# Two heads' scores from two 64-row tiles of TensorE, norms in one pass, and the residual of two attentions added by TensorE, in a chain of six attention layers

## The chip, the cores and the metric

The kernel runs on one core of a Trainium2 chip. The metric is the time of one execution on the device, in microseconds. Lower is better.

## The reference

A sequence `x` of 2 x 512 x 128 goes through four blocks, one after the other; a context of 2 x 77 x 128 gives keys and values in some of them. The first block is quantised (`_fq` rounds and clips to 8 bits); the other three are plain float32. In the order in which they are computed:

```
h1 = ln(x);  x = attn_quantised(h1, h1) + x            # a1: 16 heads of 8, keys from x
h2 = ln(x);  x = attn_quantised(h2, ctx) + x           # a2: keys from the context
h3 = ln(x);  a, g = split(h3 @ ff_w1 + b1);  x = a * gelu(g) @ ff_w2 + b2 + x     # ff0
x = ln(x + attn(x, ctx))                                # l1: 16 heads, softmax(q k / sqrt(8)) v, then Wo
h = ln(x + attn(x, x, causal=True))                     # sa: 16 heads of 8, causal, 512 keys
h = ln(h + attn(h, ctx, causal=False))                  # ca: 16 heads of 8, 77 keys
x = ln(h + relu(h @ ff_w1.T + b1) @ ff_w2.T + b2)       # ff2, its norm is ff2n
x = ln(x + attn(x, ctx, ctx, causal=True))              # l3: 8 heads of 16, no output matrix
```

`ln(y)` is `(y - mean) / std * gamma + beta` over the 128 features of a row. Nothing else couples the rows of the sequence but the attentions, and the two batches are independent.

## The kernel before, in words

Rows lie on the 128 partitions: a batch is four tiles of 128 rows (QT = 4). The whole kernel is a graph of steps (`Plan`), each with an engine, a cost, its predecessors and the PSUM place that it takes. A list scheduler in the file, with hand-searched numbers (`BONUS`, `STEP_BONUS`), puts every step into the order of its engine; at run time each engine works through its own fixed order and waits on semaphores. PSUM has six places: `P0` and `P1` are pairs of banks, `H0` and `H1` are single banks that together make a third pair, `MB` is a single bank, and `PV` is the bank of the weighted sums. A step asks for a "pair" or for a "bank". Where the planner sees a hole in TensorE's order, it puts in matmuls whose result nobody reads (`fill`, L1041), which keep that engine busy.

About the first 185 us are a1 and a2, which the change leaves nearly alone. The rest is the float part. Its attentions need float32 accuracy from bfloat16 matmuls, so each of q and k is split into three bfloat16 parts (`high`, `low`, `middle`, `lower`), and a matmul with a selector matrix (`select`, L1230, 32 rows of contraction) stacks six products of the parts of one head of 8 features into 48 rows. Two heads lie in one stack of 112 rows, one from row 0, one from row 64. `lay` copies a stack out of PSUM, queries into `BIG` (named QS in the code), keys into `KS`. The queries are stored as head pairs, but the keys one head at a time: in a head's column of KS the rows of the other head are zero, so a matmul over all 112 rows gives the scores of one head alone. It takes two copies (64 and 48 rows) to lay a stack of keys.

One group is four heads of one batch. For each group, in this order: `rows` (L1257) computes scores with queries on the partitions, `row_max` on VectorE takes their maxima, `shift` and `shift_turn` transpose these, `shift_take` and a DMA (`shift_stack`) put them into two more rows of the query stack, and `tile` (L1289, 116 rows) computes the scores again with keys on the partitions and the maximum already subtracted. `tile_exp` on ScalarE (L1783) takes the exponential, `sum` (L1308) multiplies by the values into PV, `group` copies, `return` transposes back and `divided` divides by the sum. In sa a causal mask is added by a matmul of the identity with `MASK`, one of 128 columns per head (L1261, L1292). Query tile c of sa has (c + 1) x 128 columns of `rows`, key tile k has 512 - 128k columns of `tile`.

After an attention, `turn` and `take` transpose the result, `out` (L1158) multiplies it with Wo into PSUM, and `add` on VectorE (L1507) adds it to the residual X. A norm is `stats` (L1363), `root` on GpSimd (L1823), and two passes over the rows on VectorE: `center` (L1395), which subtracts the mean and multiplies by gamma and doesn't need the root, and `final` (L1413), which multiplies by 1/std and adds beta. The next layer transposes X and ScalarE copies it out (`take`, L1669).

Of the kernel before, what the change touches and what calls it, by code (L numbers as in the profile page):

```python
# [28 lines left out]
P = 128  # L29
# [18 lines left out]
SHIFT_ROW = 112  # L48
# [11 lines left out]
        "L1_bq", "L1_bk", "L3_bq", "L3_bk"]  # L60
# [74 lines left out]
for L_ in FLOAT_LAYERS:  # L135
    L_.row_steps = ([(0, 0)] if L_.self_attention else []) + [(c, p) for c in range(L_.self_attention, L_.chunks)
                                                             for p in range(2)]
    L_.lays = {w: [(hf, s) for hf in range(2) for s in range(2 if w == "q" or L_.self_attention else 1)] for w in "qk"}
    L_.half = (lambda i: i // 2) if L_.H == H0 else (lambda i: i)
    L_.tile_steps = [(k, p) for k in range(L_.key_tiles) for p in range(2) if (k, p) != (3, 1)]  # L140
# [18 lines left out]
    ('', 'a2', 1): -17, ('', 'a2_o', 0): -600, ('', 'a2_o', 1): 786, ('', 'ca', 0): -1319, ('', 'ca', 1): 1258,  # L159
    ('', 'ca_o', 0): 2859, ('', 'ca_o', 1): 336, ('', 'ca_x', 0): 532, ('', 'ca_x', 1): -831, ('', 'ff0', 0): 462,  # L160
# [5 lines left out]
    ('', 'sa', 0): -1433, ('', 'sa', 1): -754, ('', 'sa_o', 0): -1101, ('', 'sa_o', 1): -1011, ('', 'sa_x', 0): -130,  # L166
# [148 lines left out]
class Plan:  # L315
# [47 lines left out]
    def quantised(self):  # L363
        for part, (cost, landing) in enumerate(((0.94, 2.5), (4.6, 2.3), (1.4, 6.5), (1.4, 17.0), (5.0, 20.0))):
            self.step("SP", ("load", part), 0, cost, [("load", part - 1)] if part else [], landing=landing)
        for b in range(B):
            self.step("POOL", ("clear", b), b, 2.6, [])
# [305 lines left out]
def build(nc, book, x, ctx_t, weights, ff1, ff2, ff2b, cols, bias_cols, rows, deltas, ident_c, ident_b,  # L673
          ident_h, masks_c, head_mask_c, ones_c, selectors, zeros_c, v_c, out):
    with ExitStack() as ctx:
# [186 lines left out]
        def column_of(L, h):  # L862

            return h // 2 if L.H == H0 else h
# [1072 lines left out]
```

## Time and profile before

| | |
|---|---|
| time, median of 3 runs | 484.59 us (483.88 to 485.59) |
| the profiled execution | 483.71 us, of which 481.9 us from the first to the last instruction |
| mean granted TensorE clock | 0.976 of full speed |
| TensorE matmul busy | 415.3 us, 86% |
| VectorE busy | 389.0 us, 81% |
| ScalarE busy | 335.6 us, 70% |
| GpSimd busy | 180.4 us, 37% |

Engines: PE is TensorE, PEld its weight loads, DVE VectorE, ACT ScalarE, POOL GpSimd, SP the engine that issues DMAs. A row of the timeline has a start, a duration, the engine, the line of the kernel and the shapes. For a matmul, `116*128 116x512` means 116 rows of contraction, 128 columns of weights and 512 columns streamed. Matmuls are pipelined, so what one of them costs is the distance from its start to the next start, not its duration. A float32 matmul is recorded as two instructions. A wait row says who waited for whom.

### The profile page before, as it was taken

How to read it: one execution, taken by the hardware profiler on the slowest of the kernel's cores; microseconds unless marked ns; L12 is line 12 of the kernel's file. 1: busy time of each engine (PE TensorE's matmuls, PEld its weight loads, DVE VectorE, ACT ScalarE, POOL GpSimd, SP SyncE). 2: the span in 40 equal slices, each digit the busy share in tenths (PEclk: the TensorE clock that was granted, in tenths of full speed). 3: DMA queues.
4: the chain of work that ended last, by engine and by line, in shares of the span. 5: the costliest groups of instructions: out<-in, count | busy, mean ns of one | idle time of the engine just before them, and what ended most of it. 6: DMA issues, size and time to landing. Idle time of an engine off the chain costs nothing.

```text
span 481.9 us, 11805 instructions
## 1 busy us (share of the span) xinstructions
PE 415.3 (86%) x4187; PEld 265.0 (55%) x4209; DVE 389.0 (81%) x894; ACT 335.6 (70%) x852; POOL 180.4 (37%) x337
## 2 busy tenths in 40 slices
PE   5977777878778788898998989999999999998893
PEld 3645444555555666475645455656756636475551
DVE  6799999999999868658367799988882768697675
ACT  1797998988899999814687716686668596712471
POOL 7288888778887788811000000000010000121000
PEclk9999999999998989998999999989999999999997
DMA  7809501000000000000000000000000000000001
GB/s 232 354 14 285 127 2 59 2 2 2 1 1 3 1 2 2 1 1 1 4 2 3 2 2 3 2 2 2 1 4 3 3 2 4 2 0 1 4 3 44
DMA packets 6834, 14.29 MB, mean 30 GB/s; under 512 B 1956, under 2 KB 5108, under 8 KB 6260
## 3 DMA queue, kind: packets, MB, share of 16 engines
q1 hardware_dynamic: 6776, 13.54, 8.7%
q8 instruction: 34, 0.56, 0.5%
q14 instruction: 24, 0.20, 0.1%
HBM read 12.50 MB, written 0.52 MB: 27 GB/s over the span
## 4 chain that ended last, share of the span: by engine, by line
PE 44%; DVE 21%; ACT 13%; issue 12%; POOL 8%; DMA 1%; POOLq 0%; DVEq 0%; ACTq 0%
PE PVb L1308 7%; ACT EB L1706 6%; POOL SCRATCH L1864 6%; DVE MX L1453 5%; PE PAIR L1289 5%; PE PAIR L1257 5%; PE PAIR L1230 4%; DVE SCRATCH L1488 3%; PE PAIR L1174 2%; DVE NM L1599 2%; PE PAIR L1125 2%; PE PAIR L1172 2%; PE MBb L1187 2%; DVE NM L1596 2%; ACT SCRATCH L1783 2%
## 5 line engine op out<-in xcount | busy, mean ns | idle before, releaser
L1864 POOL TENSOR_SCALAR SCRATCH<-EB,RW 128x512 f16<-128x512 f32 (+1 forms) x224 | 122.7, 548 | 18.1 <-POOL RW L1851 0.2
L1706 ACT ACTIVATE EB<-PAIR,NM 128x512 f32<-128x512 f32 (+1 forms) x256 | 126.2, 508 | 3.1 <-ACT NM L1694 0.3
L1823 POOL TENSOR_TENSOR RS<-VE,HALF 128x4 f32<-128x4 f32 x16 | 18.6, 1164 | 248.1 <-DVE VE L1373 134.0
L1453 DVE TENSOR_REDUCE MX<-PAIR 128x2 f32<-128x1024 f32 x64 | 77.7, 1215 | 2.7 <-PE PAIR L1104 2.0
L1125 PE MATMUL PAIR<-IDH,SCRATCH 128*128 128x128 f16 (+1 forms) x640 | 49.6, 224 | 12.6 <-POOL SCRATCH L1864 6.3
L1488 DVE TENSOR_SCALAR SCRATCH<-PAIR 128x1024 bf16<-128x1024 f16 (+1 forms) x80 | 53.8, 679 | 4.5 <-PE PAIR L1125 3.9
L1706 ACT ACTIVATION_READ_ACCUMULATOR EB<-PAIR,NM 128x1 f32 x256 | 52.5, 205 | 0.0
L1125 PEld LDWEIGHTS PAIR<-IDH,SCRATCH 128*128 128x128 f16 (+1 forms) x640 | 38.9, 104 | 22.6 <-POOL SCRATCH L1864 16.6
L1289 PE MATMUL PAIR<-BIG,KS 116*77 116x512 bf16 (+4 forms) x178 | 47.1, 348 | 3.8 <-ACT EB L1783 1.3
L1104 PE MATMUL PAIR<-BIG,SCRATCH 128*128 128x512 bf16 x106 | 38.9, 390 | 9.8 <-ACT EB L1706 6.7
L1257 PE MATMUL PAIR<-KS,BIG 112*128 112x77 bf16 (+4 forms) x412 | 41.8, 233 | 2.3 <-DVE NM L1596 0.8
L1599 DVE TENSOR_REDUCE NM<-PAIR 128x8 f32<-128x616 f32 x40 | 30.5, 795 | 15.4 <-PE PAIR L1257 15.0
L1596 DVE TENSOR_REDUCE NM<-PAIR 128x2 f32<-128x1024 f32 (+2 forms) x40 | 39.0, 1007 | 4.4 <-PE PAIR L1261 3.8
L1783 ACT ACTIVATE EB<-PAIR 77x1024 f32<-77x1024 f32 (+3 forms) x43 | 37.2, 919 | 5.2 <-PE PAIR L1292 3.7
L1783 ACT ACTIVATE SCRATCH<-PAIR 77x1024 f32<-77x1024 f32 (+3 forms) x42 | 36.4, 924 | 6.0 <-PE PAIR L1292 3.3
L1041 PE MATMUL PAIR<-MASK,IDB 128*128 128x256 bf16 x239 | 33.5, 282 | 4.9 <-DMA MASK<-in_masks_c 4.9
L1230 PE MATMUL PAIR<-PARTS,BIG 32*112 32x512 bf16 (+1 forms) x384 | 34.6, 329 | 3.2 <-ACT BIG L1746 1.2
L1257 PEld LDWEIGHTS PAIR<-KS,BIG 112*128 112x128 bf16 x412 | 24.2, 101 | 16.8 <-issue 4.8
L1694 ACT ACTIVATE NM<-MX,QSc 128x2 f32<-128x2 f32 (+1 forms) x80 | 24.1, 301 | 13.0 <-DVE MX L1453 11.7
L1746 ACT CAST BIG<-PAIR 112x1024 bf16<-112x1024 f32 x24 | 23.5, 1018 | 12.8 <-PE PAIR L1230 12.7
L1144 PE MATMUL PVb<-SCRATCH 128*128 128x8 bf16 x512 | 22.3, 168 | 10.8 <-DVE SCRATCH L1488 10.6
L1789 ACT COPY OP<-PVb 128x512 f32<-128x512 f32 x28 | 16.3, 584 | 21.3 <-PE PVb L1308 21.2
(156 smaller groups left out, 828.7 us busy)
## 6 DMA issues: line engine op xcount, KB each, us to landing
BIG<-in_zeros_c SPq DMA_DIRECT2D x1, 2048.0 KB, 12.5
V<-in_v_c SPq DMA_DIRECT2D x1, 2048.0 KB
BIG<-in_zeros_c SPq DMA_DIRECT2D x1, 1792.0 KB, 7.7
Rrows<-in_rows SPq DMA_DIRECT2D x1, 1024.0 KB, 15.6
W<-in_weights SPq DMA_DIRECT2D x1, 960.0 KB
BIG<-in_selectors SPq DMA_DIRECT2D x1, 672.0 KB, 3.8
SCRATCH<-in_zeros_c SPq DMA_DIRECT2D x1, 616.0 KB, 13.6
X<-in_x SPq DMA_DIRECT2D x2, 256.0 KB, 3.2
```

Of the source, the lines that this page charges most:

```text
L1104: ins = pe.matmul(pair_of(("scores", g))[:, i, :], q, KBD[:, b, heads[i], :], start=True, stop=True)
L1125: last = pe.transpose(th[0:L.key_rows, m * P:(m + 1) * P], PQ[:, g % NR, i, j * width:(j + 1) * width], IDH[:, :])
L1230: last = pe.matmul(banks[0:SHIFT_ROW, m, at:at + n], selector(L, w, slot, part)[rows], PARTS[rows, i, part, 0:n], start=(part == 0), stop= ...
L1257: last = pe.matmul(out, QS[0:SHIFT_ROW, b, column_of(L, h), t * P:(t + 1) * P], KS[0:SHIFT_ROW, b, h, 0:n], start=True, stop=not masked)
L1289: last = pe.matmul(out, KS[0:r, b, h, k * P:k * P + kn], QS[0:r, b, column_of(L, h), lo:SEQ], start=True, stop=not L.causal)
L1453: ins = dve.tensor_reduce(MX[:, g % NR, 0:2], banks[:, :, :], AX_X, ALU.max)
L1488: dve.tensor_scalar(PT[0:kn, g % 2, :], half_of(("ptrans", g))[0:kn].bitcast(F16), ROUND_HALF + 255.0, ROUND_HALF, ALU.min, ALU.subtract). ...
L1596: ins = dve.tensor_reduce(NM[:, b, i % 2, heads, c], src[:, :, 0:(c + 1) * P], AX_X, ALU.max, negate=True)
L1599: ins = dve.tensor_reduce(NM[:, b, i % 2, heads, :], pair_of(key)[:, :, 0:QT * CTX].rearrange("p m (t c) -> p m t c", t=QT), AX_X, ALU.max ...
L1706: ins = act.activation(E[:, r, bank, at:at + L.keys], banks[:, bank, at:at + L.keys], ACT.Exp, bias=NM0[:, r, i:i + 1], scale=Scalar.scale ...
L1783: act.activation(dst, src, ACT.Exp, scale=L.scale).then_inc(*tile_exp_ready.tick((name, b, i, k, p)))
L1864: ins = pool.tensor_scalar(PQ[:, r, bank, at:at + L.keys], E[:, r, bank, at:at + L.keys], RW[:, r, i:i + 1], ROUND_HALF, ALU.mult, ALU.add)
```

## The change

1. **Keys as head pairs.** KS now holds two heads per column, as the queries do. `rows` and `tile` take one head from rows 0 to 47 (49 with the shift) and the other from row 64 on, so each matmul contracts over at most 64 rows; the two heads of a pair write to two banks. A matmul of at most 64 rows that starts at row 0 or 64 is built as a 64-row tile of TensorE, as one of 32 rows (`select`) is built as a 32-row tile. l3, whose heads have 16 features, keeps one head at a time. Laying a stack of keys is one copy, with an added column that puts the ones for the shift in (before, they were loaded once by a DMA).
2. **Masks.** In sa one mask matmul serves both heads of a bank where a step holds four heads, and all masks of a step come after its scores.
3. **Steps of sa.** Query tiles 0 and 1 and key tiles 2 and 3 are one step for four heads. Every step of `rows` and `tile` now takes a pair; before, these narrower ones took a single bank.
4. **Norms.** For l1, sa, ca and ff2n `center` is gone: VectorE makes one pass, (x - mean) / std, into N. Gamma and beta are applied by ScalarE's copy after the transpose (`take`). Where the normed rows are a residual (ca, ff2n), GpSimd applies them too (`gain`).
5. **Residual.** For sa and ca, `out` adds the residual itself: ahead of each matmul with Wo one of the transposed rows with the identity. ScalarE then copies the sum to X (`add`), and VectorE no longer adds.
6. **The rest.** `shift_stack` is two DMAs per group instead of one (one instead of two in l3). Two memsets of KS are gone. The table of numbers is a new one, so the order of steps differs from the end of a1 on.

The core of the diff:

```diff
-    L_.row_steps = ([(0, 0)] if L_.self_attention else []) + [(c, p) for c in range(L_.self_attention, L_.chunks)
-                                                             for p in range(2)]
+    L_.row_steps = [(0, 0), (1, 0), (2, 0), (2, 1), (3, 0), (3, 1)] if L_.self_attention else [(0, 0), (0, 1)]
-    L_.tile_steps = [(k, p) for k in range(L_.key_tiles) for p in range(2) if (k, p) != (3, 1)]
+    L_.tile_steps = [(k, p) for k in range(L_.key_tiles) for p in range(2) if (k, p) not in ((2, 1), (3, 1))]
...
+        def rows_of(L, h, shifted):
+
+            if L is L3:
+                return slice(0, STACK_ROWS if shifted else BLOCKS * L.dh)
+            at = 64 * (h % 2)
+            return slice(at, at + BLOCKS * L.dh + (SHIFT_PARTS if shifted else 0))
...
                 for t in range(QT):
-                    last = pe.matmul(bank[:, t * P:(t + 1) * P], OT[:, b, t * P:(t + 1) * P], weight(LAYERS[name].w[3]),
-                                     start=True, stop=True)
+                    if name in TURNED_BACK:
+                        pe.matmul(bank[:, t * P:(t + 1) * P], HT[:, b, t * P:(t + 1) * P], IDF[:, :], start=True, stop=False)
+                    last = pe.matmul(bank[:, t * P:(t + 1) * P], taken_rows(name, b)[:, t * P:(t + 1) * P], weight(LAYERS[name].w[3]),
+                                     start=name not in TURNED_BACK, stop=True)
...
+                if L.self_attention:
+                    each = range(2) if c < 2 else (p,)
+                    for at, q in enumerate(each):
+                        for m in range(2):
+                            h = GROUP * i + 2 * q + m
+                            r, column = rows_of(L, h, False), column_of(L, h)
+                            pe.matmul(banks[:, m, at * n:(at + 1) * n], QS[r, b, column, c * P:(c + 1) * P],
+                                      KS[r, b, column, 0:n], start=(at == 0), stop=False, skip_group_check=True)
+                    last = Tensor.mask(banks, len(each), n, c * P, 0, P)
...
+            def mask(banks, heads, n, at, kind, rows):
+
+                pe = nc.tensor
+                for m in range(2):
+                    out = banks[0:rows, m, 0:heads * n].rearrange("p (q c) -> p q c", q=heads)[:, :, at:at + P]
+                    last = pe.matmul(out, IDB[:, 0:rows], MASK[:, 2 * kind:2 * kind + heads, :], start=False,
+                                     stop=True, skip_group_check=True)
+                return last
```

TensorE in sa, where the projection (`HT,W` 128x512) of batch 1's queries or keys falls between scores. Scores are `KS,BIG` (rows) and `BIG,KS` (tile), masks `MASK,IDB`. Before:

```order
L1257 MATMUL PAIR<-KS,BIG 128x256
L1261 MATMUL PAIR<-MASK,IDB 128x128
L1078 MATMUL MBb<-HT,W 128x512
L1289 MATMUL PAIR<-BIG,KS 128x384
L1292 MATMUL PAIR<-MASK,IDB 128x128
L1289 MATMUL PAIR<-BIG,KS 128x384
L1292 MATMUL PAIR<-MASK,IDB 128x128
L1201 MATMUL PAIR<-HT,W 128x512
L1204 MATMUL PAIR<-W,HT 128x128 x4
```

And now:

```order
L1091 MATMUL MBb<-HT,W 128x512
L1270 MATMUL PAIR<-KS,BIG 128x512 x2
L1290 MATMUL PAIR<-MASK,IDB 128x128 x2
L1216 MATMUL PAIR<-HT,W 128x512
L1219 MATMUL PAIR<-W,HT 128x128 x4
L1270 MATMUL PAIR<-KS,BIG 128x128 x4
L1290 MATMUL PAIR<-MASK,IDB 128x256 x2
L1339 MATMUL PVb<-EB,V 32x512 x4
```

A score of one head and its mask alternated, all with the full array of 128 rows; now the scores of two or four heads (64-row tiles) stand together, and their masks (128 rows) behind them.

TensorE at the end of ca, batch 1, where scores (`BIG,KS` 77x512), sums (`PVb`), returns (`IDF,OP`) and a select of l3's keys (`PARTS,BIG`) take turns. Before:

```order
L1289 MATMUL PAIR<-BIG,KS 77x512 x4
L1308 MATMUL PVb<-SCRATCH,V 32x512 x4
L1289 MATMUL PAIR<-BIG,KS 77x512 x4
L1230 MATMUL PAIR<-PARTS,BIG 112x77 x12
L1320 MATMUL MBb<-IDF,OP 128x128 x4
L1308 MATMUL PVb<-SCRATCH,V 32x512 x4
```

And now:

```order
L1245 MATMUL PAIR<-PARTS,BIG 114x77 x12
L1339 MATMUL PVb<-SCRATCH,V 32x512 x4
L1318 MATMUL PAIR<-BIG,KS 77x512 x6
L1351 MATMUL MBb<-IDF,OP 128x128 x4
L1339 MATMUL PVb<-SCRATCH,V 32x512 x4
L1245 MATMUL PAIR<-PARTS,BIG 114x77 x12
```

The kinds take turns as before, but the 77x512 scores are of 64 rows now, so that they differ in the tile's shape from the returns beside them too.

VectorE around the norm of ca, batch 0. Before:

```order
L1507 TENSOR_TENSOR X<-X,MBb 128x512
L1363 BN_STATS ST<-X 128x6 x4
L1367 BN_AGGR MV<-ST 128x2 x4
L1373 TENSOR_SCALAR VE<-MV 128x4
L1395 SCALAR_TENSOR_TENSOR N<-X,MV,Rrows 128x128 x4
L1408 TENSOR_SCALAR VE<-RS 128x4
L1410 RECIPROCAL RS<-VE 128x4
L1413 SCALAR_TENSOR_TENSOR X<-N,RS,Rrows 128x128 x4
```

And now:

```order
L1397 BN_STATS ST<-X 128x6 x4
L1401 BN_AGGR MV<-ST 128x2 x4
L1407 TENSOR_SCALAR VE<-MV 128x4
L1664 RECIPROCAL RD<-MBb 128x16
L1669 TENSOR_TENSOR N<-MBb,RD 128x4x32
L1441 TENSOR_SCALAR VE<-RS 128x4
L1443 RECIPROCAL RS<-VE 128x4
L1422 TENSOR_SCALAR N<-X,MV,RS 128x128 x4
```

The addition ahead of the statistics and the first pass over the rows (L1395) are gone from VectorE; a division of another group stands where the pass stood.

## Rows read from the trace of the kernel before

**Rows 1.** The page's part 2: 40 slices of the span.

```profile
PE   5977777878778788898998989999999999998893
DVE  6799999999999868658367799988882768697675
```

**Rows 2.** Stretches of the span (us), busy us and instructions of each engine.

```profile
12.00:185.00 173.00, 137.83 (x1615) 93.49 (x1638) 160.17 (x316) 153.15 (x535) 136.18 (x264) 0.97 0.19 60
260.00:320.00 60.00, 56.49 (x480) 31.54 (x477) 53.20 (x97) 36.70 (x51) 1.68 (x2) 0.99 0.01 2
320.00:350.00 30.00, 30.00 (x316) 21.16 (x318) 24.96 (x36) 19.94 (x29) 0.00 (x0) 0.96 0.01 2
350.00:425.00 75.00, 72.10 (x742) 42.07 (x742) 50.78 (x154) 54.01 (x82) 5.38 (x4) 1.00 0.01 3
425.00:455.00 30.00, 27.05 (x245) 18.51 (x245) 25.88 (x82) 7.54 (x11) 5.54 (x4) 1.00 0.01 1
```

**Rows 3.** The chain that ended last, in time: start, us, what.

```profile
273.27 1.22 DVE KS L1560
274.50 1.24 DVE KS L1560
...
288.76 1.00 ACT KS L1746
...
427.25 1.10 DVE N L1395 x4
...
445.07 1.13 DVE N L1395 x4
```

**Rows 4.** Timeline of TensorE's matmuls in sa.

```profile
362.61 0.22 PE L1292 MATMUL PAIR<-MASK,IDB 128*128 128x128 bf16 x1
362.67 0.38 PE L1289 MATMUL PAIR<-BIG,KS 116*128 116x512 bf16 x1
362.89 0.22 PE L1292 MATMUL PAIR<-MASK,IDB 128*128 128x128 bf16 x1
363.04 0.85 PE L1230 MATMUL PAIR<-PARTS,BIG 32*112 32x512 bf16 x6
363.82 0.28 PE L1289 MATMUL MBb<-BIG,KS 116*128 116x256 bf16 x1
363.94 0.22 PE L1292 MATMUL MBb<-MASK,IDB 128*128 128x128 bf16 x1
```

**Rows 5.** Timeline of TensorE's matmuls in ca.

```profile
406.41 0.45 PE L1257 MATMUL PAIR<-KS,BIG 112*128 112x77 bf16 x8
406.69 1.03 PE L1289 MATMUL PAIR<-BIG,KS 116*77 116x512 bf16 x4
407.56 1.05 PE L1158 MATMUL MBb<-W,HT 128*128 128x128 f32 x8
408.45 0.39 PE L1273 MATMUL PAIR<-IDB,SP 128*80 128x128 bf16 x4
...
411.85 0.50 PE L1230 MATMUL PAIR<-PARTS,BIG 32*112 32x77 bf16 x12
412.28 0.65 PE L1320 MATMUL MBb<-IDF,OP 128*128 128x128 f32 x4
```

**Rows 6.** VectorE, ScalarE, GpSimd from 185 us: busy us, mean ns, idle before.

```profile
L1395 DVE SCALAR_TENSOR_TENSOR N<-X,MV,Rrows 128x128 f32<-128x128 f32 x40 | 11.3, 345 | 0.1
L1596 DVE TENSOR_REDUCE NM<-PAIR 128x2 f32<-128x1024 f32 x16 | 19.1, 1219 | 1.6 <-PE PAIR L1261 1.6
L1669 ACT COPY HT<-PAIR 128x512 f32<-128x512 f32 x10 | 5.9, 590 | 15.4 <-PE PAIR L1058 15.3
L1666 ACT ACTIVATE HT<-MBb,C 128x512 f32<-128x512 f32 x2 | 1.6, 794 | 1.1 <-PE MBb L1058 1.1
L1837 POOL TENSOR_TENSOR X<-X,Rrows 128x512 f32<-128x512 f32 x4 | 5.1, 1268 | 10.2 <-PE PAIR L1058 5.5 <-PE MBb L1058 3.3 <-DVE N L1384 1.2
```

**Rows 7.** Waits from 190 us: who for whom, us in total, times, longest.

```profile
PEld PAIR L1289 <- DMA BIG<-MT: 2.4, 3, 1.0
```

More of the change, by code:

```diff
@@ L357, in output @@
         self.take_rows(L.name + "_o", b, after)
-        self.step("PE", ("out", L.name, b), b, 0.90, [("take", L.name + "_o", b)], take="bank")
-        self.step("DVE", ("add", L.name, b), b, 0.72, [("out", L.name, b), bias and ("bias", bias, b)],
-                  give=("out", L.name, b))
+        turned_back = L in (SA, CA)
+        self.step("PE", ("out", L.name, b), b, 1.75 if turned_back else 0.90, [("take", L.name + "_o", b)], take="bank")
+        self.step("ACT" if turned_back else "DVE", ("add", L.name, b), b, 0.62 if turned_back else 0.72,
+                  [("out", L.name, b), bias and ("bias", bias, b)], give=("out", L.name, b))
     def quantised(self):
@@ L365, in quantised @@
             self.step("SP", ("load", part), 0, cost, [("load", part - 1)] if part else [], landing=landing)
-        for b in range(B):
-            self.step("POOL", ("clear", b), b, 2.6, [])
-        self.steps["load", 4]["after"] += [("clear", b) for b in range(B)]
         self.step("SP", ("load", 5), 0, 0.6, [("scores", BASE["a1", 0] + len(A1.units) - 1)], landing=6.0)
@@ L439, in mlp @@
         if not gated:
-            self.take_rows("ff2_x", b, [("final", "ca", b)])
-            self.step("POOL", ("bias", "ff2", b), b, 1.28, [("turn", "ff2_x", b)])
+            self.take_rows("ff2_x", b, [("final", "ca", b)], 0.72)
+            self.step("POOL", ("bias", "ff2", b), b, 1.28, [("gain", "ca", b)])
         rows = ("take", "ln3" if gated else "ff2_x", b)
@@ L522, in group @@
                 after.append(("sum", L.name, b, left))
-            self.step("PE", ("tile",) + e + (k, p), b, heads * (n + (P if L.causal else 0)) / 2380, after,
-                      take="bank" if sa and k >= 2 else "pair")
+            self.step("PE", ("tile",) + e + (k, p), b, (heads * (n / 4760 + P / 2380) + 0.08 if sa else 0.28 if L is CA or L is L1 else heads * (n + P) / 2380), after,
+                      take="pair")
             self.step("ACT", ("tile_exp",) + e + (k, p), b, 0.10 + 0.00082 * n * heads, [("tile",) + e + (k, p)],
@@ L531, in group @@
         self.step("PE", ("return",) + e, b, 0.45, [("group",) + e], take="bank")
[L532 removed]
+        self.step("DVE", ("divided",) + e, b, 0.68 if L is L3 else 0.55, [("return",) + e, L is L3 and ("gain", "ff2n", b)], give=("return",) + e)
     def float_layers(self):
@@ L1263, in rows @@
-                last.then_inc(*row_scores_ready.tick((name, b, i, c, p)))
+                banks, n = pair_of(key), (c + 1) * P if L.self_attention else CTX
+                if L.self_attention:
[7 more added lines that the diff above has]
+                    last = Tensor.mask(banks, len(each), n, c * P, 0, P)
+                else:
+                    for t in range(QT):
+                        for m in range(2):
+                            h = GROUP * i + 2 * p + m
+                            r, column = rows_of(L, h, False), column_of(L, h)
+                            masked, out = L.causal and t == 0, banks[:, m, t * n:(t + 1) * n]
+                            last = pe.matmul(out, QS[r, b, column, t * P:(t + 1) * P], KS[r, b, column, 0:n],
+                                             start=True, stop=not masked)
+                            if masked:
+                                last = pe.matmul(out, IDB[:, :], MASK[:, 0, 0:n], start=False, stop=True)
@@ L1837, in bias, with gain @@
                 pool.tensor_tensor(X[:, ts, :], X[:, ts, :], b_row, ALU.add).then_inc(*bias_added.tick((name, b)))
+            def gain(name, b):
+                pool, ts, (gamma, beta) = nc.gpsimd, tiles_of(b), GAIN_OF[name]
+                pool.wait_ge(*rows_normalised.at((name, b)))
+                pool.tensor_tensor(X[:, ts, :], N[:, ts, :], row(gamma, QT), ALU.mult).then_inc(
+                    *gain_applied.tick((name, b)))
+                pool.wait_ge(*gain_applied.last())
+                pool.tensor_tensor(X[:, ts, :], X[:, ts, :], row(beta, QT), ALU.add).then_inc(
+                    *residual_ready.tick((name, b)))
             def factor(g):
```

288 lines of the change are left out of this document (147 added, 141 removed), and 268 rows, old and new, of tables (BONUS, STEP_BONUS).

## The prediction

> **What bounds the kernel now.** I read the slices first [rows 1]: VectorE is at 90% or more for most of the first 185 us, where a1 and a2 run, and TensorE takes over from about 250 us. The stretches say it in numbers [rows 2]. From 12 to 185 us VectorE is busy for 160.2 of 173 us. From 320 to 350 us TensorE is busy all 30 us, from 350 to 425 us for 72.1 of 75. Between 260 and 320 us both are nearly full (56.5 and 53.2 of 60), so there each of them waits for the other in turn. From 425 to 455 us it is again both (27.1 and 25.9 of 30), in the last norms, and part of TensorE's work there is fill that nobody reads. The chain then shows what ends the waits in the parts that the change touches [rows 3]: the copies that lay keys, and the first pass of a norm. It holds six such copies of keys, four on VectorE (273.27, 274.50 and a like pair at 315.85) and two on ScalarE (288.76 and a second behind it), and two passes of L1395.
>
> **What a score costs now.** A matmul's price is the distance to the next start [rows 4]. 512 columns take 0.22 us (362.67 to 362.89), 256 take 0.12 (363.82 to 363.94), 128 columns of mask 0.06 (362.61 to 362.67). So `rows` of a group of four heads of sa, 1,280 columns a head, take 4 x 0.55 = 2.2 us, their 16 masks 0.95, together 3.15 us; `tile` is the same again.
>
> **What a pair costs.** No matmul of 64 rows stands in the trace; those of 32 rows do (L1230), two at a time. Six of them with 512 columns, three pairs, start at 363.04, and the next kind starts at 363.82: 0.78 us. One after the other they would need 1.3. So a pair costs about what one of its matmuls costs, and I take that for 64 rows.
>
> **What a change of shape costs.** The mask at 362.89 should be followed after 0.06 us; the 32-row tiles start after 0.15. Behind them, 0.78 us is 3 x 0.22 plus 0.12. So each change of the tile's shape, in either direction, costs about 0.09 us [rows 4]; the rest of the 0.12 is some 0.03 for a second pair right behind a first. The Trainium skill (TensorEngine Tiling (Array Packing), Key Properties) says that a change of tiling mode drains TensorE. By that rule, which speaks against this change, the trace agrees: 0.09 us each time. The page gives no price. An estimate from another page of the Trainium skill (TensorE: Matmul & The Clock Gate, Part 2: What happens when you issue a matmul), which puts the drain at about 128 cycles, would be 0.05 us at 2.4 GHz; with it, the sum below would be some 9 us lower.
>
> **TensorE's sum.** In both orders I counted where neighbouring matmuls differ in shape: 106 places before, 330 now, so 224 more, x 0.09 = +20.2 us. 192 of them are those of sa: eight groups, six steps of `rows` and six of `tile`, each entered and each left for its masks. Against them:
> - sa's scores, 8 groups x 2 x 2.2 us = 35.2, are halved: -17.6. Masks: 16 of 0.06 become 4 of 0.12 and 8 of 0.06, nothing worth naming (-0.4 in all).
> - `tile` of l1 and ca: 64 matmuls of 512 columns, 0.22 each (four in 0.87 us, 406.69 to 407.56 [rows 5]); half of 14.0 is -7.0.
> - `rows` of l1 and ca: 256 matmuls of 77 columns at 0.035 us (eight in 0.28 us from 406.41). Pairs of 77 columns in L1230 took 0.43 us for six (411.85 to 412.28), less 0.09 for the shape, 0.056 a pair: 9.0 becomes 7.2, -1.8.
> - The extra 0.03 of a second pair, in about 64 steps: +2.0.
> - `out` of sa and ca: `out` now takes 0.89 us (407.56 to 408.45) and does as much work again with the identity; four of them, +3.6.
>
> The sum is 20.2 - 17.6 - 0.4 - 7.0 - 1.8 + 2.0 + 3.6 = -1.0 us. The pairing is worth next to nothing on TensorE: what the pairs give back, the changes of shape take. In sa a group's `rows` cost 3.15 before and 1.1 + 0.92 + 12 x 0.09 = 3.10 us after.
>
> **VectorE and ScalarE.** Eight norms lose a pass of 40 rows' worth 11.3 us over ten norms, 1.13 each [rows 6]: -9.0 us. Laying keys in one copy takes away four of 1.24 us, -5.0 [rows 3], and four of 308 instead of 1,024 columns, by that share 0.37 each, -1.5. Four additions go to ScalarE, and eight maxima of 1,024 elements replace sixteen of 512, which I estimate at -4 together. VectorE loses some 20 us. Only what lies on the chain counts: the second copies of three pairs, 1.24 + 1.24 + 1.0 = -3.5 us; the two passes, 1.10 + 1.13 = -2.2 [rows 3]. ScalarE's `take` with gamma and beta costs 0.79 instead of 0.59 us [rows 6]; twice on the last path, +0.4. In the first 185 us, which VectorE bounds, the two layings of l1's keys lose such a copy of 0.37 us each: -0.8. `shift_stack` issues two DMAs per group now; TensorE waited for its one three times, 2.4 us in all [rows 7], so the second costs between 0 and as much again, and I take +0.5. GpSimd's `gain` (two passes of 1.27 us each, as `bias` makes one, L1837 [rows 6]) lies beside ff2's matmuls, and nothing in the path waits for it; without that cover it would cost 2.5 us per batch. Where VectorE waits for ScalarE's new `add` (ahead of `stats`), a maximum is queued behind it; one copy replaces one addition of the same length, so I price it at nothing, at worst 0.6 us four times.
>
> **The sum against the profiled execution:** 483.71 - 1.0 - 3.5 - 2.2 + 0.4 - 0.8 + 0.5 = 477.1 us. That execution lies 0.9 us under the median of the runs shown, so the forecast is **478 us**. About 0.3% (1.5 us) is what a measurement of this kernel can tell from no change.
>
> **The rivals.**
> - *The sum holds.* 478, with 472 to 483 as its own range: from the relief of VectorE doing more between 260 and 320 us, where TensorE is idle for 3.5 us and waits inside its busy time too, to half of the chain's savings being taken back by the next wait. Chance 0.50.
> - *A change of shape between 64 and 128 rows is cheaper than between 32 and 128.* Nothing in the trace shows it; the bound from below is nothing. At half the price TensorE loses 224 x 0.045 = 10.1 us more, nearly all of it where it is full: 468. The page's estimate gives 469. Chance 0.12.
> - *VectorE's 20 us count for more than the chain shows,* since removing a wait moves the chain to one that is also relieved, and the new order uses it: another 8 us, 470. For it: both engines alternate as bounds from 260 to 320 us. Against: from 320 to 425 us VectorE has 29 us of slack already. Chance 0.10.
> - *No change.* The gains in the chain are given back at the next engine, as TensorE's work is the same and it is full for 105 us [rows 2]: 483 to 486. Chance 0.11.
> - *Slower: places in PSUM.* Every one of sa's 12 steps per group now takes a pair, and there are three pairs; before it was 8 pairs and 6 single banks. A pair is held for the step (0.52), the reader (1.22, L1596) and the landings, about 2.0 us: 12 x 2.0 / 3 = 8.0 us per group. TensorE's own work per group is 2 x 3.10 plus the sum, the turns and the returns (about 3.1, an estimate from their columns), 9.3 us. From a hold of 2.3 us on, the places decide; at 2.6 us, with a reader that is 0.6 us late, a group takes 10.4, eight of them +9: 487 us. The Trainium skill (TensorEngine Tiling (Array Packing), PSUM Bottleneck) warns that evacuation may become the bound behind tiled matmuls. This trace cannot show it. That pairs of 64 rows do not overlap at all would also end here (17.6 us more, 495), but the pairs of 32 rows speak against it. Chance 0.17.
>
> **How the numbers follow.** Faster: 0.50 + 0.12 + 0.10 = 0.72, with nearly all of the first case; I say 0.71. Same 0.12, slower 0.17. The range goes from 467, where a cheap change of shape ends, to 486.5, which holds no change and the beginning of the slower case.
>
> **What would show it.** In the new profile: pairs of L1270 and L1318 that start within 0.01 us of each other, and 0.15 instead of 0.06 us from a mask to the next score; TensorE busy within 5 us of before, without fill; VectorE about 20 us less busy; KS copies once per stack; no L1395 but l3's; waits of TensorE's sa scores for L1596's and L1783's successors no longer than before. The prediction is wrong if the shape's change costs another price for 64 rows, if TensorE waits for pairs of banks in sa, or if the new order's gain or loss is larger than all of these terms.

## The result, and the profile after

The changed kernel takes 496.92 us (median of 5 runs, 488.30 to 497.82), the kernel before on the same chip 483.88 (483.24 to 485.59): a ratio of 1.0133 [1.0085, 1.0181]. In eleven runs of two sessions it took 488.3 to 505.4 us. The forecast was 478, its range ended at 486.5: it was wrong, on the other side of no change. A ratio in this document leaves out runs that took over 1.5% longer than the fastest of the same kernel, so two medians can lie further apart than the ratio says.

The page of the profiled execution after (494.34 us, span 492.1): busy time of each engine, then slices of the span. PEclk is the granted clock in tenths, 5 being the lower level of 1.2 GHz and 9 or more the upper, 2.4.

```profile
PE 421.6 (86%) x4155; PEld 247.1 (50%) x4155; DVE 371.0 (75%) x842; ACT 333.5 (68%) x840; POOL 182.4 (37%) x343
...
PE   5877777988778877989899989999999889998892
...
DVE  4899999999998778575376899686733755477757
...
PEclk9999999899999899998999999999999875999897
```

The row of the kernel before had 8 or 9 in each slice but the last, a 7. The stretches that answer to [rows 2], with the granted clock as the number behind the engines, then shorter stretches from 384 us on:

```profile
12.00:185.00 173.00, 139.20 (x1634) 92.50 (x1632) 158.96 (x313) 152.97 (x536) 136.81 (x264) 0.98 0.16 59
...
350.00:425.00 75.00, 70.03 (x698) 36.18 (x694) 42.21 (x124) 50.26 (x72) 3.02 (x3) 0.86 0.01 2
...
425.00:455.00 30.00, 27.67 (x203) 18.41 (x200) 20.53 (x63) 8.96 (x15) 12.17 (x10) 1.00 0.00 1
```

```profile
384.00:386.00 2.00, 1.67 (x38) 1.27 (x36) 1.85 (x12) 1.51 (x3) 0.00 (x0) 1.00 0.00 0
386.00:388.00 2.00, 1.00 (x28) 0.69 (x23) 1.93 (x6) 0.52 (x1) 1.01 (x1) 1.00 0.05 14
388.00:390.00 2.00, 1.54 (x10) 0.68 (x10) 2.00 (x5) 1.59 (x2) 0.00 (x0) 1.00 0.01 2
```

```profile
388.00:394.00 6.00, 5.54 (x30) 1.78 (x30) 3.28 (x8) 4.78 (x6) 0.00 (x0) 0.67 0.00 1
394.00:400.00 6.00, 6.00 (x40) 2.51 (x34) 2.65 (x7) 2.53 (x5) 0.00 (x0) 0.50 0.01 3
400.00:406.00 6.00, 4.24 (x50) 2.03 (x44) 3.97 (x6) 4.81 (x6) 0.00 (x0) 0.98 0.00 0
406.00:412.00 6.00, 5.93 (x66) 2.56 (x66) 4.86 (x12) 3.64 (x6) 0.00 (x0) 0.59 0.02 4
412.00:418.00 6.00, 6.00 (x36) 4.37 (x32) 2.41 (x11) 3.13 (x6) 0.00 (x0) 0.56 0.01 3
```

TensorE is busy for 4.2 of the 6 us from 384 to 390, between sa's last norm and ca; then its clock falls to the lower level for some 10 us, recovers in a pause, and falls again. The chain shows the price: one and the same `sum` of ca takes 1.87 us there, and 0.99 later.

```profile
390.76 2.00 PE MBb L1091 x2
...
396.01 1.87 PE PVb L1339 x8
...
427.43 0.99 PE PVb L1339 x8
```

What the forecast said of single matmuls came true. TensorE in sa, as in [rows 4]: a pair of 512 columns and its masks.

```profile
361.42 0.39 PE L1318 MATMUL PAIR<-BIG,KS 50*128 50x512 bf16 x2
361.74 0.28 PE L1290 MATMUL PAIR<-MASK,IDB 128*128 128x128 bf16 x2
361.96 0.34 PE L1318 MATMUL PAIR<-BIG,KS 50*128 50x384 bf16 x2
362.23 0.28 PE L1290 MATMUL PAIR<-MASK,IDB 128*128 128x128 bf16 x2
```

The pair takes 0.32 us to the next start, 0.22 for one matmul and 0.10 for the change of shape; two masks take 0.22, twice 0.06 and 0.10. Such a step is 0.54 us long. The planner's code has `heads * (n / 4760 + P / 2380) + 0.08` for it, 0.40 us.

The groups on VectorE that answer to [rows 6], of the whole span, and the waits for the shift rows ([rows 7]):

```profile
L1422 DVE TENSOR_SCALAR N<-X,MV,RS 128x128 f32<-128x128 f32 x56 | 16.1, 350 | 1.4 <-POOL RS L1871 1.1
L1599 DVE TENSOR_SCALAR KS<-PAIR,C 114x308 bf16<-114x308 f32 (+1 forms) x10 | 8.3, 834 | 8.8 <-PE PAIR L1245 5.0 <-issue 3.8
```

```profile
PEld PAIR L1318 <- DMA BIG<-MT: 4.1, 5, 1.3
```

### The profile page after: what moved, and what is told of

It reads as the page before. It is cut to its first block, busy times and chain, and to the rows that moved or that the text cites. A ratio compares the mean times of both kernels' runs of the same rounds, so it can differ in the third digit from the quotient of the medians.

```text
span 492.1 us, 11663 instructions
## 1 busy us (share of the span) xinstructions
PE 421.6 (86%) x4155; PEld 247.1 (50%) x4155; DVE 371.0 (75%) x842; ACT 333.5 (68%) x840; POOL 182.4 (37%) x343
## 4 chain that ended last, share of the span: by engine, by line
PE 42%; DVE 22%; ACT 13%; issue 11%; POOL 8%; DMA 3%; SPq 0%; POOLq 0%; DVEq 0%; ACTq 0%
PE PVb L1339 7%; POOL SCRATCH L1922 7%; DVE MX L1489 6%; ACT EB L1758 5%; PE PAIR L1318 4%; PE PAIR L1290 4%; PE PAIR L1245 3%; DVE SCRATCH L1524 3%; PE PAIR L1189 2%; ACT EB L1836 2%; DMA BIG<-SCRATCH 2%; PE PAIR L1270 2%; ACT SCRATCH L1836 2%; PE MBb L1351 2%; PE PAIR L1187 2%
## 5 line engine op out<-in xcount | busy, mean ns | idle before, releaser
L1117 PE MATMUL PAIR<-BIG,SCRATCH 128*128 128x512 bf16 x128 | 44.3, 386 | 6.5 <-ACT EB L1758 3.0
L1836 ACT ACTIVATE EB<-PAIR 77x1024 f32<-77x1024 f32 (+3 forms) x44 | 40.0, 939 | 6.4 <-PE PAIR L1290 3.5
L1836 ACT ACTIVATE SCRATCH<-PAIR 77x1024 f32<-77x1024 f32 (+3 forms) x44 | 39.1, 946 | 5.2 <-PE PAIR L1318 2.6
L1635 DVE TENSOR_REDUCE NM<-PAIR 128x2 f32<-128x1024 f32 (+1 forms) x32 | 33.7, 1086 | 7.6 <-PE PAIR L1290 7.5
L1318 PE MATMUL PAIR<-BIG,KS 50*77 50x512 bf16 (+5 forms) x208 | 34.3, 345 | 4.3 <-DVE NM L1638 1.3
L1245 PE MATMUL PAIR<-PARTS,BIG 32*114 32x512 bf16 (+1 forms) x384 | 34.0, 333 | 4.2 <-ACT BIG L1799 1.1
L1799 ACT CAST BIG<-PAIR 114x1024 bf16<-114x1024 f32 x24 | 23.8, 1013 | 15.1 <-PE PAIR L1245 14.9
L1053 PE MATMUL PAIR<-MASK,IDB 128*128 128x256 bf16 x208 | 29.6, 282 | 5.1 <-DMA MASK<-in_masks_c 5.1
L1290 PE MATMUL PAIR<-MASK,IDB 128*128 128x128 bf16 (+1 forms) x192 | 30.8, 242 | 0.0
L1157 PEld LDWEIGHTS PVb<-SCRATCH 128*128 128x128 bf16 x512 | 18.2, 97 | 24.6 <-DVE SCRATCH L1524 23.7
```

Of the source, the lines that this page charges most:

```text
L1117: ins = pe.matmul(pair_of(("scores", g))[:, i, :], q, KBD[:, b, heads[i], :], start=True, stop=True)
L1157: last = pe.matmul(o, ptv[:, c:c + P], VI[:, b, j, h * DH0:(h + 1) * DH0], start=(j == 0), stop=(j == QT - 1))
L1245: last = pe.matmul(banks[0:STACK_ROWS, m, at:at + n], selector(L, w, slot, part)[rows], PARTS[rows, i, part, 0:n], start=(part == 0), stop ...
L1290: last = pe.matmul(out, IDB[:, 0:rows], MASK[:, 2 * kind:2 * kind + heads, :], start=False, stop=True, skip_group_check=True)
L1318: last = pe.matmul(out, KS[r, b, column, k * P:k * P + kn], QS[r, b, column, lo:SEQ], start=(at == 0), stop=not L.causal, skip_group_check ...
L1836: act.activation(dst, src, ACT.Exp, scale=L.scale).then_inc(*tile_exp_ready.tick((name, b, i, k, p)))
```

## The experiments

Times are medians; the kernel before took 484.2 to 485.2 us (its median) in these sessions, and each ratio is against its runs of the same session.

| run | us | ratio [95%] | mean clock of its runs |
|---|---|---|---|
| after_again | 497.1 | 1.0207 [1.0149, 1.0266] | 0.927 to 0.972 |
| fill_ca | 488.9 | 1.0080 [1.0047, 1.0113] | 0.961 to 0.986 |
| masks64 | 488.2 | 1.0062 [1.0035, 1.0088] | 0.948 to 0.969 |
| fullrows | 487.3 | 1.0057 [1.0035, 1.0080] | 0.979 to 0.994 |
| masks64_fill | 483.0 | 0.9932 [0.9886, 0.9978] | 0.967 to 0.991 |
| norm_twice | 499.0 | 1.0311 [1.0263, 1.0359] | 0.950 to 0.964 |
| keys_twice | 501.0 | 1.0305 [1.0245, 1.0364] | 0.942 to 0.962 |
| full_ca | 489.9 | 1.0105 [1.0061, 1.0149] | 0.969 to 0.984 |
| before_one_pass | 482.5 | 0.9964 [0.9944, 0.9983] | 0.976 to 0.990 |
| before_one_copy | 480.3 | 0.9900 [0.9862, 0.9938] | 0.979 to 0.993 |
| no_identity | 489.3 | 1.0053 [1.0014, 1.0092] | 0.961 to 0.981 |
| masks64_full_fill | 479.6 | 0.9901 [0.9869, 0.9934] | 0.984 to 0.993 |
| before_both | 478.0 | 0.9866 [0.9851, 0.9881] | 0.982 to 0.988 |
| after_full_fill | 486.4 | 1.0039 [1.0025, 1.0052] | 0.983 to 0.994 |
| after_reordered | 479.7 | 0.9902 [0.9879, 0.9926] | 0.973 to 0.989 |
| masks64_reordered | 473.1 | 0.9770 [0.9753, 0.9786] | 0.988 to 0.992 |
| before_full_fill | 484.4 | 1.0002 [0.9985, 1.0019] | 0.983 to 0.992 |
| before_reordered | 479.9 | 0.9920 [0.9893, 0.9947] | 0.980 to 0.996 |

### The clock

**after_again**, nothing edited. 

> The changed kernel once more, nothing edited. Theory 1 (the clock): most of the 13 us between 483.9 and 496.9 is TensorE's granted clock, which in the profiled run fell to its lower level for about 20 us of the attention to the context; the times then follow the mean granted clock: runs with a clock of 0.945 to 0.955 take 494 to 498 us, runs with 0.97 to 0.98 take 487 to 489 us, and both kinds come again. Theory 2 (the work): the kernel is some 10 us slower by its instructions, and 488 was an exception: all runs take 494 to 498 us whatever the clock.

In its runs a clock of 0.972 goes with 490.6 us, 0.954 with 495.3, 0.945 with 497.7, 0.941 with 500.9 and 0.927 with 505.4. With the five first runs a line through all eleven loses 3.4 us per 0.01 of clock and has 487 us at 0.98, where the kernel before has 485. So most of the difference, some 10 of 12 us, goes with the clock; theory 1 holds, though its one run at 0.972 took 490.6 us and not 487 to 489.

**fill_ca.** 

> Edit: in the planner's time 370 to 410 us (the start of the attention to the context) a gap of 0.3 us instead of 0.7 us is enough for filler matmuls; 15 more of them in some dozen places, nothing else changes. Theory 1 (the clock fell because TensorE paused between 384 and 390 us): the clock stays up in most runs, mean granted clock 0.97 or more, time 487 to 490 us. Theory 2 (work and waits): no change, 494 to 499 us. If the pauses are other ones than those filled, the clock still falls and the time stays at 494 to 498 us: then theory 1 needs another place.

```
-            if until - since < FILL_GAP:
+            if until - since < (0.3 if 370 < since < 410 else FILL_GAP):
```

**full_ca.** 

> Edit on the changed kernel, without extra fill: only in the attention to the context the score matmuls contract over all 112 rows of both heads (scores of two heads are added there; this part of the computation is changed), so no pairs and no 64-row tiles there; the self-attention keeps its pairs. TensorE has some 5 us more to do in this layer. Theory 1a (the clock fell there because the pairs left TensorE with less to do around the pauses): the clock between 380 and 430 us is 0.93 or more and the kernel, with more work, is faster than the changed one: 487 to 490 us against 497. Theory 1b (only the pauses count, which this edit leaves as they are): it falls as before, 496 to 500 us.

```
             at = 64 * (h % 2)          # rows_of
+            if L is CA: return slice(0, 112)
```

Stretches of 390 to 430 us: of the changed kernel's second profile (after_again), of fill_ca, and of full_ca. The number behind the engines is again the granted clock.

```profile
390.00:430.00 40.00, 37.37 (x302) 18.28 (x306) 22.28 (x65) 28.67 (x40) 2.98 (x3) 0.74 0.01 2
```

```profile
390.00:430.00 40.00, 38.08 (x370) 20.77 (x370) 24.55 (x73) 28.18 (x41) 4.83 (x4) 0.98 0.01 3
```

```profile
390.00:430.00 40.00, 36.81 (x341) 20.65 (x342) 24.70 (x73) 29.83 (x41) 5.83 (x5) 0.96 0.01 3
```

Fifteen matmuls that nobody reads bring the clock there from 0.74 to 0.98 and the kernel from 497 to 489 us. So does making ca's scores longer: full_ca gives TensorE more work and the kernel is 7 us faster. Both outcomes are those of theory 1 and 1a. With the pairs but the pauses filled the clock stays up, and with the pauses but no pairs in ca it does too; so here it took both, pauses and the shorter work around them. fullrows, below, says the same of all pairs together.

**after_full_fill.** 

> Edit on the changed kernel: only the rule for filler matmuls of masks64_full_fill (a planned gap of 0.3 us from 205 us on, 0.9 of it), masks as in the changed kernel. Theory: 11 of its 13 us over the kernel before are the granted clock, so with the clock at 0.985 or more in all runs it takes 485 to 487 us. Rival (fillers only help where shape changes inside the steps are gone): 490 us or more.

```
-            if until - since < FILL_GAP:
+            if until - since < (0.3 if since > 205 else FILL_GAP):
...
-  int((FILL_SHARE if before else 0.5) * (until - since - 0.25) / 0.107)
+  int((0.9 * (until - since - 0.1) if since > 205 else ...) / 0.107)
```

Its clock, the whole span in slices:

```profile
PEclk9999999999999999999999999999999999999997
```

With the clock up throughout, the changed kernel takes 486.4 us, 2 us more than before. The same rule does nothing for the kernel before. **before_full_fill:** 

> Edit on the kernel before: only the filler rule of the runs above. The clock of before is 0.983 in the mean already. Theory: the order and the fillers of before fit its work, so no more than 1 us is to be had, 483 to 485 us. Rival (fillers of this rule speed up any kernel by several us): 480 us or less, and then after_full_fill has to be compared with this.

It took 484.4, as expected. So the clock accounts for 10.5 us by the medians (496.9 to 486.4). By the ratios, 1.0133 and 1.0207 against 1.0039, it is 5 and 8 us, as they leave out the longest runs. The rest of the miss, from 478 to 486.4, is something else.

Where that rest is lost can be seen between these two kernels with the same filler rule. VectorE starts the statistics of a norm once all rows of its batch are summed. Here are the last norm of sa and the last norm of ca, in before_full_fill and then in after_full_fill:

```profile
385.89 0.87 DVE L1364 BATCH_NORM_STATS2 ST<-X 128x6 f32<-128x128 f32 x4
425.79 0.86 DVE L1364 BATCH_NORM_STATS2 ST<-X 128x6 f32<-128x128 f32 x4
```

```profile
382.01 0.87 DVE L1398 BATCH_NORM_STATS2 ST<-X 128x6 f32<-128x128 f32 x4
427.00 0.87 DVE L1398 BATCH_NORM_STATS2 ST<-X 128x6 f32<-128x128 f32 x4 [1.66 <-ACT X L1722]
```

At the end of sa the changed kernel is 3.9 us ahead; at the end of ca it is 1.2 us behind. Between the two TensorE spends 6.9 us in fillers and is idle for 1.4 (3.6 and 0.5 in before_full_fill): what the changes saved up to there is waited away in ca. No run says whether ca's steps or their order do it.

### Pairs, masks and shape changes

**fullrows.** 

> Edit: every score matmul of the three layers with pairs contracts over all 112 rows of both heads, so the scores of the two heads are their sum (this part of the computation is changed); no pairs, no 64-row tiles, no changes of shape for them; the layout, norms, the addition by TensorE and the order of all steps stay. By the terms of the forecast: 17.6 us for scores and 8.8 us for rows and tiles of the other layers come back, 224 changes at 0.09 (20.2 us) and 2.0 us of second pairs go: about 4 us more of TensorE work, so 491 to 494 us at an unfallen clock. If the pairs were themselves the trouble (they leave TensorE at a low load, and the clock falls), this kernel keeps its clock at 0.975 or above and takes 486 to 492 us in all its runs.

```
-            at = 64 * (h % 2)
-            return slice(at, at + BLOCKS * L.dh + (SHIFT_PARTS if shifted else 0))
+            return slice(0, 112)
```

487.3 us, 10 us less than the changed kernel, with more work for TensorE and no filler more. Its clock was 0.979 to 0.994 in all ten runs, so the second of the two outcomes came, the pairs as the trouble of the clock. Against 486.4 for after_full_fill (clocks 0.987 and 0.988 in the mean), all pairs and all their shape changes together are worth some 1 us. The forecast's terms for them (20.2 - 17.6 - 7.0 - 1.8 + 2.0) gave 4.2; as the two kernels differ in their fillers too, 1 us is an estimate. Between the first and the last `sum` of sa lie 76.5 us here and 76.3 in the changed kernel.

**masks64.** 

> Edit: the causal masks of the causal self-attention are added by two matmuls over 64 rows for each head instead of one over 128 rows (a second identity and mask with the halves exchanged, 4 more small loads), so that scores and masks of a step share one shape of tile and run two at a time. 96 steps no longer change the shape inside them: some 100 to 190 changes fewer at 0.093 us each, 9 to 18 us of TensorE. Theory 1 (TensorE's shape changes set the pace of the self-attention): the 74 us between its first and last sum of values fall to 60 to 67 us, and the kernel, at the clock of 0.975, takes 473 to 480 us. Rival (the exponentials of ScalarE set the pace there, 0.8 busy): not more than 3 us less, 484 to 488 us at that clock; with a fallen clock 5 to 9 us more in either case.

```
-    for m in range(2):
-        last = pe.matmul(out, IDB[:, 0:rows], MASK[:, kind..], ...)
+    for ident, masks in ((IDB, MASK), (IDX, MASKX)):   # IDX, MASKX: halves exchanged
+        for m in range(2):
+            r = slice(64 * m, 64 * m + 64)
+            last = pe.matmul(out, ident[r, 0:rows], masks[r, kind..], ...)
```

Timeline of TensorE in sa, masks64:

```profile
330.54 0.29 PE L1325 MATMUL PAIR<-BIG,KS 50*128 50x128 bf16 x4
330.67 0.27 PE L1297 MATMUL PAIR<-MASK,IDB 64*128 64x256 bf16 x2
...
331.18 0.39 PE L1325 MATMUL PAIR<-BIG,KS 50*128 50x512 bf16 x2
331.39 0.23 PE L1297 MATMUL PAIR<-MASK,IDB 64*128 64x128 bf16 x2
331.45 0.23 PE L1297 MATMUL PAIR<-MASKX,IDX 64*128 64x128 bf16 x2
331.51 0.34 PE L1325 MATMUL PAIR<-BIG,KS 50*128 50x384 bf16 x2
```

The step of 512 columns (331.18 to 331.51) is 0.33 us long instead of 0.54. The four matmuls of 128 columns, two pairs, take 0.12 us of it. Sa's first to last `sum` of values:

```profile
L1346 PE MATMUL PVb<-EB,V x12: 486/592/617, 299.9 to 300.8; 128*32 128x512 f32 x8, 128*32 128x384 f32 x4
```

```profile
L1346 PE MATMUL PVb<-SCRATCH,V x28: 272/379/592, 369.5 to 371.2; 128*32 128x384 f32 x8, 128*32 128x256 f32 x8, 128*32 128x128 f32 x8, 128*32 128x512 f32 x4
```

71.3 us instead of 76.3: 5 us less for an expected 9 to 18 us of TensorE's work, between the outcomes of theory 1 (60 to 67 us) and of its rival (not more than 3 us less). So TensorE's shape changes set part of sa's pace and other engines the rest. The kernel took 488.2 at a clock of 0.948 to 0.969, against 0.979 to 0.994 in fullrows; the fall again lies in ca. The slices of the whole span:

```profile
PEclk9999998999999989998999999999999665999897
```

**masks64_fill** and **masks64_full_fill** join the two edits. 

> Edit: masks64 and fill_ca together (64-row masks in the causal self-attention, and 15 more filler matmuls around the start of the attention to the context). masks64 alone took 488.2 us at a mean granted clock near 0.96, with TensorE at 0.73 between 380 and 430 us. Theory 1 (the pauses in that stretch bring the clock down): the stretch keeps a clock of 0.95 or more, the mean is 0.975 or more, and the kernel takes 479 to 483 us, below the kernel before (484.4). Rival (the clock falls because of the work as such, and fills only helped where the self-attention came before it): 486 to 489 us.

> Edit: masks64, and from 205 us on a planned gap of 0.3 us is enough for filler matmuls and they take 0.9 of it (489 of them in 107 places instead of 323 in 52). masks64 with the 15 fillers around one stage took 483.0 us, 477.8 at a clock of 0.991. If only the pauses of TensorE bring its clock down, the mean clock is 0.985 or more in all runs and the kernel takes 477 to 480 us, 1% below the kernel before. Rival (so many fillers delay the steps behind them by as much as they win): 482 to 486 us.

483.0 and 479.6 us: both times are those of theory 1, the first at the edge of its band, and the second is 1% under the kernel before. The clocks fall just short of the forecast in places (0.93 from 380 to 430 us in the profile of masks64_fill, where 0.95 was said; 0.984 in one run of masks64_full_fill, where it was 0.985). Against after_full_fill (486.4), which differs in the masks alone, the 64-row masks are worth 6.8 us once the clock is kept.

### The terms of the chain

**before_one_pass, before_one_copy, before_both:** the savings, made in the kernel before.

```
 def center(name, b):
+    if name != "l3": return          # and `final` reads X
...
-    for dst, src in laid_from(*step):
+    for dst, src in laid_from(*step)[:1]:
```

> Edit on the kernel before: eight of the ten norms leave out their first pass (the mean is not subtracted and gamma not multiplied; this part of the computation is missing), 1.1 us of VectorE less in each, order of all steps unchanged. The forecast's term: 2.2 us less on the path, 482 to 483 us against 484.5. If such a pass counts as adding one did in the changed kernel (8.8 us of VectorE cost 10 us): 476 to 479 us. Rival (the place of the waits is set by the order, so what is freed here is waited elsewhere): 484 to 485 us.

> Edit on the kernel before: laying keys as heads makes one copy instead of two (the keys of the odd heads are left out of the computation), 1.24 us of VectorE or 1.0 us of ScalarE less for each of eight pairs and less for the short ones, order unchanged. The forecast's terms: 3.5 and 0.8 us, 480 us. If it counts as the doubled copies did in the changed kernel (+12 us): 473 to 477 us. Rival (freed time is waited elsewhere): 483 to 485 us.

> Edit on the kernel before: before_one_pass and before_one_copy together (482.5 and 480.3 us against 484.5). If the savings of the chain add up in the order of before, as the forecast added them: 478 us, 6.3 less. If the chain moves to another wait after the first: 480 us, no better than one of them.

-2.1, -4.2 and -6.7 us (against 484.5, 484.5 and 484.8). The forecast's terms were -2.2 and -4.3, and in the order of before they add up.

**norm_twice, keys_twice:** the same passes and copies doubled in fill_ca, the extra result going to a tile of its own.

```
-    for t in range(b * QT, (b + 1) * QT):
+    for dst in (NX, N):
+        for t in range(b * QT, (b + 1) * QT):
...
+    nc.vector.tensor_scalar(<tile nobody reads>, src, ones_of(step[1]), None, ALU.add)
     ins = nc.vector.tensor_scalar(dst, src, ones_of(step[1]), None, ALU.add)
```

> Edit on fill_ca (488.9 us, 485.2 to 493.5): in the eight norms without gamma and beta VectorE makes its pass over the rows twice, the first time into a tile that nobody reads; 1.1 us more in each, as before the change. The forecast's term was 2.2 us on the path for the passes of two norms: by it 491 us. Rival (norms are not on the path that counts, or what they free is taken by the next wait): 488 to 490 us, no difference that this measurement can tell.

> Edit on fill_ca (488.9 us): each copy that lays keys is made twice, the first time into a tile that nobody reads, as the kernel before made two copies; 1.28 us (VectorE) and 1.11 us (ScalarE) more for each of eight copies of self-attention keys, 0.52 us for each of twelve others. The forecast's terms were 3.5 us for three pairs of copies and 0.8 us in the quantised part: by them 493 us. Rival (TensorE's place in the order, not these copies, sets the time): 488 to 490 us.

+10 and +12 us by the medians, +11 and +11 by the ratios (1.0311 and 1.0305 against 1.0080, of another session): several times the terms, and neither they nor the rivals came true. The clocks fell to 0.950 to 0.964 and 0.942 to 0.962, from fill_ca's 0.975 in the mean; at the 3.3 us per 0.01 of fill_ca's own runs that is 5 and 9 us of it. So by this estimate a delay on the chain here is paid twice, once by itself and once as a pause that costs the clock.

**no_identity.** 

> Edit on fill_ca (488.9 us): the output projections of the two attentions of layer 2 leave out the matmuls with the identity, which add the residual (the residual is missing from the computation). The forecast's term: TensorE has 3.6 us less to do, so 485 us if that sum sets the time. If they lie on the chain of both batches' norms in two layers, as the gap after them suggests, as much or some 1 us more: 484 to 485 us. Rival (they fill time in which TensorE waits anyway, and keep its clock up): 488 to 492 us.

```
-                    if name in TURNED_BACK:
-                        pe.matmul(bank.., HT.., IDF[:, :], start=True, stop=False)
```

489.3 us, no gain by the median; the ratio, 1.0053 against 1.0080, would allow 1 us, within the intervals. The clocks were 0.961 to 0.981. Its three runs at 0.977, 0.981 and 0.971 took 484.0, 483.9 and 485.2, where fill_ca had 485.4 to 491.0 at clocks of 0.971 to 0.979. So perhaps some 3 us are saved, as the term said, and lost again by the clock; with seven runs at lower clocks this split is only an estimate from these times.

### The order of the steps

**after_reordered, masks64_reordered, before_reordered.** From 195 us on every engine's order was found again by moving single steps in the planner's own model of the kernel, and it stands in the kernel as a list. The planned times, and with them the places in PSUM and the fillers, are new too (398 fillers in after_reordered, 489 in after_full_fill).

```
+ORDER = {'PE': [...], 'DVE': [...], ...}     # steps by number, for each engine
+TIMES = [...]                                # start, end, place in PSUM of each step
...
+        self.order = {e: [keys[i] for i in o] for e, o in ORDER.items()}
+        self.start = {k: t[0] for k, t in zip(keys, TIMES)}
+        self.end = {k: t[1] for k, t in zip(keys, TIMES)}
+        self.place = ...
```

In TIMES of after_reordered the steps of `rows` in sa last 0.47 to 0.64 us, where the planner had 0.37 to 0.54, and those of `rows` and `tile` in l1 and ca 0.36 and 0.33, where it had 0.23 and 0.28. In masks64_reordered they have the planner's own lengths, and in before_reordered too.

> Edit on after_full_fill: the same steps in another order on every engine from 195 us on, found with the true lengths of TensorE's steps with pairs (0.11 us more per step of the causal self-attention, 0.36 and 0.33 us for rows and tile of the two others); the order in the changed kernel was laid out for shorter ones. Theory A (the saving of 7 us that the forecast summed up is lost in that order, which does not fit the steps' real lengths): 477 to 480 us. Theory B (it is lost in the steps themselves: pairs of banks, two heads in one step, the moved addition): 484 to 487 us, as after_full_fill.

> Edit on masks64_full_fill (479.6 us, 0.990 of before): the order of all engines from 195 us on found again for its steps. Theory A gives some 5 to 7 us less, 473 to 476 us; theory B gives 479 to 480 us.

> Edit on before_full_fill: its order from 195 us on found again in the same way and the same search time as in after_reordered. If the new order helps each kernel equally, 478 to 480 us, and the changed kernel's steps bring nothing (after_reordered took 479.7). If the steps of the changed kernel are worth some of the 7 us that the forecast gave them, before_reordered stays 2 us or more above after_reordered: 481 to 484 us.

479.7 against 486.4 with the old order, 473.1 against 479.6, and 479.9 against 484.4. Of each kernel's order some us could be had: 6.7, 6.5 and 4.5. The times are those of theory A, but its reason, an order that doesn't fit the real lengths, is not shown: masks64_reordered gains as much with the planner's own lengths, and the kernel before gains 4.5. With a new order each, the kernels before and after both stand at 480: the outcome in which the steps of the changed kernel bring nothing. The clock of masks64_reordered, the fastest of all:

```profile
PEclk9999999999998999999999999999999999998998
```

## Why the prediction was wrong

**What held.** Pairs of 64 rows run two at a time, and a change of shape costs 0.087 us at the least of 199 places of masks64, 0.094 at the first quartile and 0.098 in the median (the upper half holds waits too), and 0.10 in the rows of the changed kernel above: 0.09 was right, or 0.01 low, and the rival that wanted it cheaper (468 or 469 us) is refuted. The Trainium skill (TensorEngine Tiling (Array Packing), Key Properties) says that a mode change drains TensorE; the trace agrees that each change costs time, 0.09 us. VectorE is 18.0 us less busy (forecast 20). Passes and copies were worth 2.1 and 4.2 us in the kernel before (forecast 2.2 and 4.3). TensorE's wait for the shift rows grew from 2.4 [rows 7] to 4.1 us in the first profile, 1.7 instead of the +0.5 of the forecast, but with the clock kept it is 0.8 (after_full_fill; 1.1 in before_full_fill), so the second DMA costs nothing that shows there. With `before_both` the kernel before reaches 478.0, the very figure of the forecast, whose other terms (-1.0, +0.4 and +0.5) all but cancel: the savings of the chain are real in the order that they were read from.

**What failed** is the step "The sum against the profiled execution: 483.71 - 1.0 - 3.5 - 2.2 + 0.4 - 0.8 + 0.5 = 477.1 us". It set new work into the old execution, with the clock and the order of before.

1. *The clock*, 10.5 us (shown by after_full_fill against the changed kernel, with before_full_fill as the control, and by fill_ca, full_ca and fullrows, which each win 7 to 10 us). The forecast said that TensorE's work stays equal and gave the clock no term. The work may stay equal in the sum, but not in each stage: in ca the pairs take it away (7.0 and 1.8 us in l1 and ca by the forecast's own terms) where TensorE pauses for sa's last norms, and the shape changes that weigh it up stand in sa. No clock of less than 8 tenths stood in the slices of before between the first and last, and no rival of the forecast spoke of it.
2. *Savings that the next wait takes back*, 8.4 us (478 to 486.4 with the clock kept), only in part explained. All pairs together are worth some 1 us of time (fullrows), where their terms gave 4.2: some 3 us. The rest of what was won up to the end of sa is waited away in ca, as the norms' rows above show. after_reordered shows that another order has 6.7 us back, but the same search has 4.5 us back in the kernel before, so most of that gain is not particular to the changed kernel's order. The forecast gave the order itself no term, and named its gain or loss only as a thing that could make it wrong.

**The rivals.** The slower case (487 us) named places in PSUM. It priced sa at 9 us more, but from the first to the last `sum` of sa lie 77.0 us in after_full_fill and 81.6 in before_full_fill. TensorE's scores do wait longer there for the readers of their banks, 4.2 us in all against 1.1, but sa gets shorter all the same; that rival had the right side for a reason that the runs don't bear out. "No change", 483 to 486, whose mechanism is that the next engine takes the gains back, comes closest to what the kernel does once the clock is kept: 486.4.

**What stays open.** The kernel before with a new order (479.9) equals the changed one with a new order (479.7), although its passes and copies cost 6.7 us in the old order. The searches may differ in quality by some us, and what the change saves may be what a better order saves too; no run tells these apart, and none splits the loss in ca between its steps and its order. Nor is it shown which pause starts each fall of the clock: after_again fell already near 288 us, the first profile did not.

## What to carry to other kernels

Work taken from TensorE is only a saving where TensorE then has something else to do: look, stage by stage, at what it does around its pauses, and price a fall of the granted clock there (here 3.4 us per 0.01 of the mean) beside the saving. Put neighbouring matmuls that accumulate together, masks too, into one tile shape; halves exchanged in a second copy of the constants make that possible for 0.33 instead of 0.54 us per step, 6.8 us in the whole kernel. Where a change comes with a new order of steps, have the order of the kernel before found again by the same means before you judge the change: here that alone made both equal.

## What the runs showed that was not expected

- Fifteen matmuls that nobody reads made a kernel 8 us faster (496.9 to 488.9), and longer matmuls in one layer 7 us (full_ca).
- The changed kernel's time follows its mean clock at 3.4 us per 0.01 and spreads over 17 us (488.3 to 505.4), the kernel before over 5 us (482.0 to 487.5, in all sessions). With the clock kept by fillers the spread is 2.4 us.
- At the lower clock a `sum` of ca took 1.87 us instead of 0.99 and TensorE was busy for all 6 us from 394 to 400; in the slices of the page a fallen clock looks like a full engine.
- A further pair behind a pair in the same shape can cost no more than its own columns: in masks64 one of 128 columns starts 0.06 us after the one before (331.39 to 331.45), where the forecast had put 0.03 us on top.
